# Second attention layer: combining a batch's weighted sums and adding them to x, on VectorE instead of GpSimd

## The diff under test

`combine` and `add` are no longer in GpSimd's stream for the first seven batches. VectorE runs `combine` at h = 0 of the next step, right behind the evacuation of the last head, and the reciprocal and `add` at h = 1; the reciprocal stood at h = 3. The last batch had both on VectorE already.

```diff
@@ gpsimd, step
                 if q >= 0:
                     R.pool_gate(pool, q)
-                if done and not ends(b):
-                    combine(pool, b - 1, 1 - s)
-                if done and not ends(b):
-                    add(pool, b - 1)
                 if q >= 0:
                     R.pool_scatter(pool, q, 0)
@@ vector, step
                     if h == 0 and done:
                         sum_parts(b - 1, 1 - s, NH - 1)
+                        combine(dve, b - 1, 1 - s)
+                    if h == 1 and done:
+                        dve.wait_ge(s_sum, b)
+                        dve.reciprocal(rden[:, :, :, :], t1[:, :, :, HD:C]).then_inc(s_rden, 1)
+                        add(dve, b - 1)
                     if h == 0 and 0 <= r < B:
                         dve.wait_ge(s_x, r + 1)
                         R.dve_statistics(dve, r)
@@
                     if h == 3 and q >= 0:
                         R.dve_place(dve, q)
-                    if h == 3 and done:
-                        dve.wait_ge(s_sum, b)
-                        dve.reciprocal(rden[:, :, :, :], t1[:, :, :, HD:C]).then_inc(s_rden, 1)
```

## The program it belongs to

```python
def _L1_gnn_ref(h, adj_mask, W, a):
    Wh = (h @ W).reshape(b, n, H, HD).transpose(0, 2, 1, 3)
    e = e1[:, :, :, None] + e2[:, :, None, :]
    e = jnp.where(mask, -jnp.inf, e)
    e = jnp.where(e >= 0, e, ALPHA * e)
    attn = jax.nn.softmax(e, axis=-1)
    h_prime = jnp.einsum('bhij,bhjd->bhid', attn, Wh)
    return h_prime.transpose(0, 2, 1, 3).reshape(b, n, D_OUT)
...
x = x + _L1_gnn_ref(_layernorm(x, axis=-1), adj, L1_gnn_W, L1_gnn_a)
x = x + _L1_ffn_ref(_layernorm(x, axis=-1), ...)
```

## The kernel as it stood

| | before |
|---|---|
| device time, median of 3 | 1685.12 us |
| the profiled execution's own time | 1685.88 us |
| its span in the profile | 1683.9 us |
| VectorE busy | 1102.9 us (65% of the span) |
| GpSimd busy | 880.9 us (52%) |
| a step of the second attention in the middle (statistics of one to the next) | 1142.98 to 1211.19 us |
| VectorE's `add`, two operations, at the last batch | 1225 and 1224 ns |
| GpSimd's `combine`, four operations, medians of seven | 2076, 2781, 2367, 4487 ns |
| GpSimd's `add`, two operations, medians of seven | 1933, 2192 ns |

### One profiled run, no edit

The page is one execution under the profiler, slowest core; times in us unless marked ns, Lnnn a source line. Parts: engine busy times, 40 slices in busy tenths (PEclk is TensorE's granted clock), DMA queues, the critical chain, the costliest instruction groups (busy, mean ns, idle before and its releaser), DMA issues. The chain is left out here.

```text
span 1683.9 us, 31285 instructions
## 1 busy us (share of the span) xinstructions
PE 1103.8 (66%) x11083; PEld 1011.3 (60%) x11083; DVE 1102.9 (65%) x2450; ACT 1046.0 (62%) x1456; POOL 880.9 (52%) x694
## 2 busy tenths in 40 slices
PE   3677777751577780247777777786764079999960
PEld 2677677651566670136667676676763069999950
DVE  5698888762344440977999999999995223334424
ACT  5576666631555550079999998989972056666630
POOL 1013555577377775310321477766788626666650
PEclk9888988875799995569898888898886579999985
DMA  7753444113555542721222232322211355555528
GB/s 215 250 180 119 147 148 144 56 41 111 154 170 166 159 132 66 229 73 65 90 92 74 76 118 75 106 89 89 96 53 48 112 170 166 168 166 163 164 77 257
DMA packets 166122, 213.69 MB, mean 127 GB/s; under 512 B 29812, under 2 KB 121102, under 8 KB 164944
## 3 DMA queue, kind: packets, MB, share of 16 engines
q1 hardware_dynamic: 147792, 175.99, 33.2%
q0 software_dynamic: 18176, 35.72, 6.2%
HBM read 156.71 MB, written 58.56 MB: 128 GB/s over the span
## 5 line engine op out<-in xcount | busy, mean ns | idle before, releaser
L474 POOL DMA_INDIRECT y_dram<-f_ys,f_Xb x312 | 338.4, 1085 | 180.9 <-DVE f_ys L495 96.8
L1631 ACT ACTIVATE g_near<-g_s_row,g_steep 128x1024 fp8e4<-128x1024 f32 x400 | 420.9, 1137 | 16.8 <-issue 16.5
L185 POOL DMA_INDIRECT xs_dram<-r_row,r_pos x256 | 318.6, 1244 | 128.8 <-issue 79.6
L1575 PE MATMUL g_bp<-g_G,g_near 128*128 128x102 bf16 x4096 | 239.3, 229 | 149.7 <-DVE g_near L1441 149.4
L1575 PEld LDWEIGHTS g_bp<-g_G,g_near 128*128 128x128 fp8e4 x4096 | 231.3, 110 | 162.6 <-issue 162.4
L541 PEld LDWEIGHTS f_ops<-f_w,f_g 128*128 128x128 f32 x1872 | 243.3, 194 | 14.3 <-ACT f_g L577 0.4
L541 PE MATMUL f_ops<-f_w,f_g 128*128 128x128 f32 x1872 | 250.5, 278 | 0.0
L577 ACT ACTIVATE f_g<-f_hps,f_ex 128x512 f32<-128x512 f32 x234 | 160.7, 688 | 99.8 <-PE f_hps L533 99.0
L917 PE MATMUL attout<-V,Pt 128*128 128x129 f32 x1024 | 151.7, 310 | 27.6 <-DVE Pt L756 27.6
L917 PEld LDWEIGHTS attout<-V,Pt 128*128 128x128 f32 x1024 | 142.7, 223 | 28.9 <-DVE Pt L756 28.9
L1441 DVE TENSOR_TENSOR g_near<-g_near,g_mask 128x2048 uint32<-128x2048 uint32 x64 | 154.5, 2414 | 5.4 <-ACT g_near L1631 2.6
(11 more groups left out here) (237 smaller groups left out, 2094.2 us busy)
## 6 DMA issues: line engine op xcount, KB each, us to landing
raw<-in_adj SPq DMA_DIRECT2D x64, 512.0 KB, 7.3
g_s_row<-rows_dram SPq DMA_DIRECT2D x64, 512.0 KB, 3.7
f_Xb<-xs_dram SPq DMA_DIRECT2D x78, 288.0 KB, 3.0
f_w<-in_L_ffn_W SPq DMA_DIRECT2D x78, 256.0 KB
f_w<-in_L_ffn_W SPq DMA_DIRECT2D x78, 128.0 KB
mask_dram<-mask SPq DMA_DIRECT2D x16, 512.0 KB, 3.9
g_near<-y_dram SPq DMA_DIRECT2D x8, 1024.0 KB, 7.1
g_mask<-mask_dram SPq DMA_DIRECT2D x8, 1024.0 KB, 5.1
```

Of the source, the lines that this page charges most:

```text
L185: pool.indirect_dma_start(rows_d, bass.IndirectOffsetOnAxis(ap=pos[:, c % 2, k, t:t + 1], axis=0), row[:, c % RB, k, t, :], None, bounds_c ...
L474: pool.indirect_dma_start(y_d.rearrange("n k d -> (n k) d"), bass.IndirectOffsetOnAxis(ap=Xb[:, i % XB, r, D:D + 1].bitcast(U32), axis=0), ...
L1575: ins = pe.matmul(bp[h % 2][:, t // 4, (t % 4) * 6 * C:(t % 4 + 1) * 6 * C], near[:, k % 3, j, t * P:(t + 1) * P], G[:, s, j, h, :, :], st ...
L1631: ins = act.activation(near[:, k % 3, j, :], s_row[:, k % 3, :], ACT.Relu, scale=STEEP, bias=steep[:, s, j, h:h + 1], saturate=False)
```

## A guess before measuring

The prediction took VectorE, almost never idle, to bound the middle steps at 68.2 us a step. Minus 3 us (load), plus 2 (order) and minus 3 (end) made a gain of 4 us: 1681 us, range 1674 to 1688.

## On the chip

New time over old: 1.0037, so close to no change.

The kernel after takes 1688.96 us, the median of 12 runs (1686.93 to 1693.13), beside 1682.65 us for the kernel before in 12 runs (1680.13 to 1685.73). The ratio is 1.0037, with a 95% interval of 1.0026 to 1.0047: slower by 6.3 us. The 1685.12 us given further up for the kernel before are the median of the first three of its runs.

A forecast was written before the change was run, and what follows sets the result against it.

The forecast's parts named there:

- The slower case: ScalarE's chain loses 1.2 us in each of six steps, VectorE saves nothing, end gives 3 us: 1689 us; slower 0.21.
- VectorE's load: Middle steps: 7.6 us of moved work comes in, contention with GpSimd goes; minus 0.5 us a step, 3 us in all.
- the case of a quiet GpSimd: On VectorE, two comparisons take 1.42 us when GpSimd is quiet, 5.20 and 3.40 us while it runs `combine` and `add`.
- The order of the work: Late `near` at h = 1 and 2 delays ScalarE through TensorE's sums; 0.3 us in each of six steps, plus 2 us.
- The end: Last step: scatters start some 5 us earlier without `add`, VectorE's 1.72 us wait is in that queue; about minus 3 us.

## Afterwards

### Why the prediction was wrong

It forecast 1681 us, a gain of 4 us on the 1685.12 us of the first three runs; the kernel lost 6.3 us on the 1682.65 us of twelve, to 1688.96 us, outside the range of 1674 to 1688 us. The slower case that it named gave 1689 us, the time measured, but from other terms: nothing saved on VectorE and 1.2 us a step for the order. That match is luck.

The main cause is where the reciprocal and `add` stand, not the engine that they run on. With them alone moved from head 1 to head 4, all else as in the change, the kernel took 1673.86 us, 0.9951 of the one before in place of 1.0037, and the five middle steps took 338.8 us in place of 350.9 (342.9 before). This also takes `add` from ahead of the router's shift; with the shift alone put ahead of `add` the ratio was 1.0022, so the place of the two pieces still makes 0.0071 of a ratio, 12 us.

**VectorE's load: right.** The step was: 7.6 us of work comes in, about 8 us of contention with GpSimd goes, so minus 0.5 us a step (its own figures, 7.6 and 8.3 us, give 0.7). Over the five middle steps VectorE's busy time fell from 328.4 to 324.4 us, 0.8 us a step. Two comparisons take 1.4 us everywhere now, where they had taken 5.20 and 3.40 us beside GpSimd. With the reciprocal and `add` late, the five steps are 4.1 us shorter than before. That is the size of this term, though such a difference of single executions is rough: of the 4.1 us 1.7 lie at b = 2, a step that varies by over 2 us between executions of nearly the same code (see the end of this section). The Trainium skill says under "SBUF — State Buffer", in "Who interferes with whom", that a VectorE operation in a two-port mode, or one with two SBUF inputs beside a GpSimd operation that reads SBUF, and the GpSimd operation block each other fully, and that the order of issue decides who waits. The trace of before agrees for the operations moved: the comparisons lose 3.8 us beside `combine` at 1151.43 us, while GpSimd's last addition, issued 0.14 us behind a join of 2.27 us, takes 4.49 us and the join loses nothing. Beside GpSimd's power it shows no such block: along its row of 3.41 us two comparisons keep 1.42 us and a join, issued 1.3 us behind it, 2.29 us. The pair of comparisons that the prediction took for the case of a quiet GpSimd, 1.42 us, is this very one.

**The order of the work: the step that failed.** The prediction saw `near` come 4 to 5 us late at heads 1 and 2 (measured: 5.3 and 3.9 us), saw the way over TensorE's sums to ScalarE, and put 0.3 us a step on it, 2 us in all. It took a comparison to wait for the sums of two heads before, where the code has three. With the load taken off, the order cost 12.1 us over five steps, 2.4 us each: the difference between the change (350.9 us) and the same work with `add` late (338.8 us). That is eight times the term. What was counted wrong is where the relief from contention lies. In a middle step (b = 5), between the joins of head 0 and head 2, VectorE gets `combine` (5.2 us), the reciprocal and `add` (3.0 us), and is rid of 3.8 us on a pair of comparisons and 0.5 us on a small operation: `near` of head 2 comes 3.9 us late, at 22.7 us of the step in place of 18.8. The rest of the relief, with the reciprocal's old place at head 3, comes at heads 3 and 4, where by 37.8 us VectorE is even 0.6 us ahead. By then it is too late. ScalarE's comparison of head 5 needs the sums of head 2: they end 0.1 us ahead of its start, at 26.8 us of the step before and 29.8 us after. TensorE transposes the router's rows only behind the sums of head 3, and in the kernel before ScalarE had but 1.7 and 1.6 us of waits ahead of head 5 and of the copy of these rows. The factors slip from 42.1 to 45.0 us of the step, and VectorE, early, waits 3.06 us for them. The prediction had let the lateness use up the slack ahead of head 7 and took the catching up at head 4 as the end of it.

With the reciprocal and `add` late, `near` of head 2 is 0.9 us late, inside the slack. With `combine` late too, at head 3, it is 4.3 us early, and the kernel took 0.9942 of the one before; the intervals of the two ratios (0.9933 to 0.9968 and 0.9929 to 0.9955) overlap, so the place of `combine` is not shown to matter. There the delay has another way: TensorE waited 5.29 us for a copy of VectorE's that stood behind `combine`, and the factors were late too, at 44.2 us. So head 2 is the deadline that the change missed, not the only one in a step.

**A wait that looked like the cause and wasn't.** The change adds a wait of 18.3 us in six pieces on ScalarE, for the router's shift (`r_nb`), which now stands behind `add`. With the shift ahead of `add` the wait fell to 1.0 us and the middle steps kept their 350.9 us; the ratio was 1.0022 (1.0013 to 1.0032) beside 1.0037 (1.0026 to 1.0047), so a part of the loss, some 3 us by the two ratios, is not excluded. With such a wait put into the kernel before, 14.7 us in six pieces and nothing else changed, the ratio is 0.9991 (0.9981 to 1.0001). ScalarE waits for the sums of head 2 in any case, and a wait ahead of that one only shortens it: at b = 5 it stood 1.71 us ahead of head 5 in the kernel before, and not at all with the new wait of 3.23 us in front.

**The way back to VectorE is not one wait.** With the factors made before the comparison of head 6, VectorE no longer waited for them (17.9 us in six waits gone), but the middle steps fell by only 2.1 us, to 348.8, and the ratio to 1.0013 (1.0002 to 1.0024). It waited 11.6 us for ScalarE's first copy into `G` and 7.7 us for TensorE's sums over the mask instead. The ratios give back 0.0024, 4 us of the loss; the trace shows less, and nearly all of its 2.1 us in one step, b = 6, while the four steps before it kept their length. So VectorE's wait for the factors shows that ScalarE is late, but it is not the only way back. How the loss divides over such waits was not measured.

**The end: the size right, the way half right.** The step was: the scatters start some 5 us earlier, VectorE's 1.72 us wait for GpSimd's power goes, and 3 us reach the end. The last step fell from 56.28 to 52.90 us, 3.4 us. The scatters start 3.2 us earlier in it, not 5, as they now wait for VectorE's `r_pos`, and the wait for the power is gone. But that wait is only half of the 3.4 us. The other 1.7 us come from VectorE, which no longer loses time beside `combine` and `add` and at the join of head 5 is already 2.3 us ahead of the kernel before (39.6 us in place of 41.9); the prediction had no term for that in this step.

**What stays open.** The pair of profiled executions shows the stage only 1.8 us longer (middle steps plus 8.1, step 1 minus 2.3, last step minus 3.4, after it minus 0.6), where the medians differ by 6.3 us. Executions differ by themselves: the step b = 2 took 68.55 us in the kernel before and 66.18 us with only the router's shift late, while the four steps behind it agree within 0.1 us each. No run shows which of the terms was smaller in the timed executions.

### What to carry to other kernels

When work moves to a pipelined engine, the sum of its load says little: compare, deadline by deadline, when each thing that others wait for is ready, and place the work behind the deadlines that have little slack. Here 3.0 us of work ahead of a deadline with 1.7 us of slack turned 8 us of gain into 6 us of loss, though VectorE's busy time fell. And a new wait in the trace is a suspect only: put it alone into the kernel before, and see whether the later waits shrink by as much.

### What was not expected of the hardware

GpSimd's power operation does not hold up VectorE as `combine` does, though its row is longer: 3.41 us, where the first three operations of `combine` take 2.07, 2.78 and 2.37 us. Spans on GpSimd are rough in a profile, so for how long the power was at work inside its row is not shown. In the kernel before, a middle step:

```profile
1146.19 3.41 POOL L173 TENSOR_TENSOR r_pwo<-r_pwi,r_pwc 128x16 f32<-128x16 f32 x1 [5.74 <-DVE r_pwi L229]
1147.50 2.29 DVE L1441 TENSOR_TENSOR g_near<-g_near,g_mask 128x2048 uint32<-128x2048 uint32 x1
...
1158.46 2.27 DVE L1441 TENSOR_TENSOR g_near<-g_near,g_mask 128x2048 uint32<-128x2048 uint32 x1
1158.60 4.49 POOL L1208 TENSOR_TENSOR g_t<-g_t 128x1088 f32<-128x1088 f32 x1
```

Beside the power (128x16) two comparisons keep their 1.42 us and the join its 2.29 us. In the last step of before the joins beside `combine` take 4.30 and 4.46 us, and GpSimd's last addition only 2.82 us: there the join is the one that comes second.

```profile
1221.76 2.78 POOL L1204 TENSOR_TENSOR g_t<-g_Af,g_Bf 128x1088 f32<-128x1088 f32 x1
1222.39 4.30 DVE L1441 TENSOR_TENSOR g_near<-g_near,g_mask 128x2048 uint32<-128x2048 uint32 x1
...
1228.67 2.82 POOL L1208 TENSOR_TENSOR g_t<-g_t 128x1088 f32<-128x1088 f32 x1
1229.18 4.46 DVE L1441 TENSOR_TENSOR g_near<-g_near,g_mask 128x2048 uint32<-128x2048 uint32 x1
```
